# A first stage put in another order, and maxima banks that all use the same row halves

## The chip, the cores and the metric

The kernel runs as one program on all eight cores of one Trainium2 chip. Each core computes the output rows of a quarter of the queries of one of the two batches. The metric is the device time in microseconds of the slowest core, from launch to end; several executions are taken and the median is given.

## What is computed

```python
xn = layernorm(x)                                  # x: (2, 1024, 128) fp32
Q, K, V = heads(xn @ WQ), heads(xn @ WK), heads(xn @ WV)   # 16 heads of 8
score = Q @ K.T / sqrt(8) + causal_mask
p = exp(score - max(score)); p = p / sum(p)
attention = (p @ V) @ WO
dense = fp8(xn as bf16) @ fp8(kernel) * (s_in * s_k) + bias    # cast to bf16
out = x + attention + dense
```

## The kernel before

**Work of a core.** 256 queries (every fourth row of the sequence, so that the causal work is shared evenly) against 1,024 keys. The queries lie in 8 strips of 32 rows, the keys in 8 tiles of 128; strip s needs key tiles 0 to s. The 16 heads go in four groups of 4.

**Maxima first.** The softmax needs each row's maximum as a bias in the scores. So for each group the scores are first computed once only for their maxima, in 10 banks of PSUM (`A_BANKS`: pieces of column, strip, first tile, number of tiles; up to 512 columns). In a bank the four heads of the group take 32 partitions each. `max_scores` (L709) issues one matmul for each head and piece: 64 rows (contraction) by 32 columns (the strip), so that it uses a 64x32 piece of the 128x128 array, whose column is the head's and whose row half is `half_of(n)` (L722): `(n // 2 + i) % 2` for head n and bank i. So heads 0 and 1 of an even bank use rows 0 to 63 and heads 2 and 3 rows 64 to 127, and in an odd bank it is the other way round. Masks are added by small bf16 matmuls (L741). DVE reduces each bank to its maxima (L582, L578) and frees it (`bank_free`). Three banks are in the ring (`A_RING`), so PE waits for DVE to be done with the bank three units before.

**Group 0** works on fp32 queries and keys directly (`q_first`, made by DVE at L561 from `qk`, ACT's copy of the projections), since the split parts are not there yet. Each fp32 matmul leaves two records in the profile. **Groups 1 to 3** work on bf16 parts: ACT and POOL split `qk` into three bf16 parts (`cut_part` on ACT, `take_rest` and `take_low` on POOL), and DMAs spread their rows over `qt` (queries, `spread_queries`) and `kr` (keys, `spread_keys`, in two halves n = 0 and 1), six row sets each. Group 1's first bank waits for the first half of the keys and all queries (`wait_rows`, L704).

**Turn.** When a group's ten banks are reduced, DVE joins the maxima and splits them into three bf16 parts (L591 to L601), PE adds them transposed to the queries (`turn_max`, L745: L752 copies the queries, L760 adds the maxima; strips in `SWAPPED`, which were in odd banks, take theirs from the other half of the partitions), and ACT (DVE for the last group) writes the result to `qz`. Then `scores` (L792, masks L798), exponentials on ACT (L499) and `values` (L811) follow in 5 steps for each group. `plan()` writes out PE's order: pairs of maxima banks of the next group lie between the score and value steps of this one; after two banks of group 1 comes the turn of group 0. ACT, DVE and PE walk the same list.

**The first stage.** x arrives in three chunks: the queries (2 tiles), and two halves of the keys (4 tiles each). DVE takes the statistics in two lots (the first two chunks, then the last), ACT the square root (`take_std`), DVE the reciprocal (`take_rstd`) and the normalised tiles, of which POOL makes two (`POOL_TILES`: tile 5 and tile 9). PE transposes (`turn_x`, L666), ACT copies (`take_xnT`, L447), PE projects (`project`, L674; V by `project_v`, L682, 8 records for each half), ACT copies out (`take_qk` L452, `take_v` L464). On PE the third chunk's transposes and its projection both follow bank 1 of group 0, and both halves of V follow bank 7 (`SECOND_HALF + 1`). The banks 6 to 9 need the second half of the keys. After its first-stage work ACT loads the table of the exponential (L487). SP issues most of the spreading DMAs, ACT three of them.

**Dense product.** POOL quantises (25 small instructions) and PE multiplies after group 3's maxima.

Of the kernel before, what the change touches and what calls it, by code (L numbers as in the profile page):

```python
# [33 lines left out]
QT = SQ // 128  # L34
NT = KT + QT
# [16 lines left out]
HALF = 64  # L52
# [32 lines left out]
CHUNKS = [(0, QT), (QT, KT // 2), (QT + KT // 2, KT // 2)]  # L85
LOTS = [range(0, QT + KT // 2), range(QT + KT // 2, NT)]

POOL_TILES = [QT + 3, NT - 1]
CUTS = [slice(128 * first, 128 * (first + tiles)) for first, tiles in CHUNKS]


# [6 lines left out]

A_BANKS = [
    [(0, 7, 0, 4)], [(0, 6, 0, 4)], [(0, 4, 0, 4)], [(0, 5, 0, 4)], [(0, 3, 0, 4)], [(0, 2, 0, 3)],
    [(0, 7, 4, 4)], [(0, 6, 4, 3)], [(0, 0, 0, 1), (128, 4, 4, 1)], [(0, 1, 0, 2), (256, 5, 4, 2)],
]
SECOND_HALF = 6
SWAPPED = {s for i, pieces in enumerate(A_BANKS) if i % 2 for _, s, _, _ in pieces}

STEPS = [(0,), (7, 1), (6, 2), (5, 3), (4,)]  # L110
NSTEP = len(STEPS)
# [57 lines left out]
def layer_kernel(nc, xk, xq, w_in, wf, s_in, s_k, bias, consts_in, bits_in, out):  # L169
    ctx = ExitStack()  # L170
    with ctx:
# [136 lines left out]
        def spread_queries(eng, p):  # L308
            eng.wait_ge(part_ready[p], 1)
            for i in Q_TERMS[p]:  # L310
                eng.dma_start(qt[i:128:8, :, :].rearrange("p a t -> p (a t)"), parts[:, p, 0:SQ]).then_inc(q_loaded, 16)
# [17 lines left out]
        @block.sync  # L329
        def _(sp):  # L330

            load_x(sp, 0, xq)
            sp.dma_start(consts[:], consts_in).then_inc(consts_loaded, 16)
            load_x(sp, 2, xk[1])
            for n, w in enumerate((s_in, s_k)):
                sp.dma_start(scales[:, n:n + 1], w.rearrange("(a n) -> a n", a=1).broadcast_to([128, 1])).then_inc(f_loaded, 16)
            sp.dma_start(bias_sb[:], bias.rearrange("(a n) -> a n", a=1).broadcast_to([128, D])).then_inc(f_loaded, 16)
            sp.dma_start(wf_sb[:], wf).then_inc(f_loaded, 16)

            sp.wait_ge(qt_zero, 1)
            spread_queries(sp, 0)
            sp.wait_ge(rows_set, 1)
            spread_keys(sp, 0, 0)
            spread_queries(sp, 1)
            spread_keys(sp, 1, 0)
            spread_keys(sp, 0, 1)
            spread_queries(sp, 2)
            spread_keys(sp, 2, 0)  # L350

            sp.wait_ge(y_done, QT)
            sp.dma_start(out.rearrange("(t p) d -> p t d", p=128), y[:]).then_inc(stored, 16)
            sp.wait_ge(stored, 16)

        @block.gpsimd
        def _(pool):


            pool.memset(kr[:].rearrange("p n a t -> p (n a t)").bitcast(fp32), BF16_ONES).then_inc(rows_set, 1)  # L360
            pool.memset(max_parts[:].rearrange("p g s c -> p (g s c)").bitcast(fp32), 0.0).then_inc(max_zero, 1)
            pool.memset(vr[:, :, H * VC:], 1.0).then_inc(vr_set, 1)
            pool.memset(vr_heads[:, :, :, DK], 1.0).then_inc(vr_set, 1)
            pool.wait_ge(rstd_ready, 1)
            normalise_tile(pool, POOL_TILES[0]).then_inc(xn_ready_pool, 1)
            pool.wait_ge(rstd_ready, 2)
            normalise_tile(pool, POOL_TILES[1]).then_inc(xn_ready_pool, 1)

            def quantise(src, dst, n):


                w = src.shape[1]
                pool.tensor_scalar(f_a[:, 0:w], src, half_inverse[:, n:n + 1], FP8_TOP, ALU.mult, ALU.min)
                pool.drain()
                pool.tensor_scalar(f_a[:, 0:w], f_a[:, 0:w], -FP8_TOP, None, ALU.max)
                pool.drain()
                pool.tensor_copy(f8_big[:, 0:w], f_a[:, 0:w], saturate=False)
                pool.drain()
                pool.tensor_copy(f_c[:, 0:w], f8_big[:, 0:w])
                pool.drain()  # L380
                pool.tensor_scalar(f_b[:, 0:w], f_c[:, 0:w], -0.5, 0.5, ALU.max, ALU.min)
                pool.drain()
                pool.tensor_tensor(f_c[:, 0:w], f_c[:, 0:w], f_b[:, 0:w], ALU.subtract)
                pool.drain()
                pool.tensor_scalar(f_c[:, 0:w], f_c[:, 0:w], 2.0, None, ALU.mult)
                pool.drain()
                pool.tensor_scalar(f_a[:, 0:w], src, inverse[:, n:n + 1], 1.0, ALU.mult, ALU.min)
                pool.drain()
                pool.tensor_scalar(f_a[:, 0:w], f_a[:, 0:w], -1.0, None, ALU.max)
                pool.drain()  # L390
                pool.tensor_copy(f8_small[:, 0:w], f_a[:, 0:w], saturate=False)
                pool.drain()
                pool.tensor_tensor(f_c[:, 0:w], f_c[:, 0:w], f8_small[:, 0:w], ALU.add)
                pool.drain()
                pool.tensor_scalar(f_a[:, 0:w], f_c[:, 0:w], OVERFLOW, 0.0, ALU.mult, ALU.mult)
                pool.drain()
                return pool.tensor_tensor(dst, f_c[:, 0:w], f_a[:, 0:w], ALU.add)

            def take_rest(n):
                pool.wait_ge(part_ready[0], n + 1)
                pool.tensor_tensor(rest[:, CUTS[n]], qk[:, CUTS[n]], parts[:, 0, CUTS[n]], ALU.subtract).then_inc(rest_ready, 1)

            def take_low(n):
                pool.wait_ge(part_ready[1], n + 1)
                pool.tensor_tensor(parts[:, 2, CUTS[n]], rest[:, CUTS[n]], parts[:, 1, CUTS[n]], ALU.subtract  # L407
                                   ).then_inc(part_ready[2], 1)

            take_rest(0)  # L410
            take_rest(1)
            take_low(0)
            take_low(1)
            take_rest(2)
            take_low(2)

            pool.wait_ge(f_loaded, 64)
            pool.wait_ge(factors_ready, 3)
            quantise(wf_sb[:], w_fp8[:], 1).then_inc(w_quantised, 1)
            pool.wait_ge(xnT_ready, 1)  # L420
            pool.tensor_copy(f_x[:], xnT[:, 0:SQ])
            pool.drain()
            quantise(f_x[:], x_fp8[:], 0).then_inc(x_quantised, 1)
            pool.wait_ge(bank_free, FREED[UNIT_AT["dense", 0]])
            pool.tensor_tensor(dense_bias[:], dense[:], bias_sb[:].unsqueeze(1).broadcast_to([128, QT, D]),  # L425
                               ALU.add).then_inc(bias_added, 1)

        @block.scalar
        def _(act):
# [37 lines left out]
            take_std(0)  # L467
            take_xnT(0)
            take_xnT(1)
            take_qk(0)  # L470
            take_std(1)
            cut_part(0, 0)
            take_qk(1)
            cut_part(0, 1)
            take_xnT(2)
            cut_part(1, 0)
            cut_part(1, 1)
            take_qk(2)
            cut_part(0, 2)
            act.wait_ge(vr_set, 2)  # L480
            take_v(0)
            cut_part(1, 2)
            spread_keys(act, 1, 1)
            take_v(1)
            spread_keys(act, 2, 1)

            act.activation(warm[:], eps[:], ACT.Exp).then_inc(table_loaded, 1)  # L487

# [29 lines left out]
        def _(dve):  # L518
# [36 lines left out]
            take_moments(1)  # L555


            dve.wait_ge(consts_loaded, 16)
            dve.wait_ge(qk_ready, 1)
            for a in range(J // 2):  # L560
                last = dve.tensor_scalar(q_first[:, a, :], qk[:, 0:SQ], const("heads")[:, a:a + 1], None, ALU.mult)  # L561
            last.then_inc(q_first_ready, 1)
            take_rstd(1)
            normalise(1, LOTS[1])


            dve.wait_ge(f_loaded, 64)
# [84 lines left out]
        def _(pe):  # L652
# [56 lines left out]
            def max_scores(g, i):  # L709
# [10 lines left out]


                def half_of(n):  # L722
                    h = (n // 2 + i) % 2
                    return slice(HALF * h, HALF * (h + 1))

                for m, (col, s, first, tiles) in enumerate(pieces):
# [18 lines left out]
            def turn_max(g):  # L745

                u = UNIT_AT["turn", g]
                wait_bank(u)
                pe.wait_ge(q_loaded, 16 * TERMS)
                for h in range(2):  # L750
                    half = slice(HALF * h, HALF * (h + 1))
                    pe.matmul(ps_a[half, u % A_RING, :], ident[:, half],  # L752
                              qt[:, 2 * g:2 * g + 2, :].rearrange("p a (s r) -> p s a r", s=NS), start=True, stop=False,
                              skip_group_check=True)
                pe.wait_ge(max_ready, g + 1)
                for s in range(NS):
                    for h in range(2):
                        half = slice(HALF * h, HALF * (h + 1))
                        source = slice(HALF * (1 - h), HALF * (2 - h)) if s in SWAPPED else half
                        last = pe.matmul(ps_a[half, u % A_RING, HALF * s:HALF * (s + 1)], max_parts[:, g, s, :], ident[:, source],  # L760
                                         start=False, stop=(s == NS - 1), skip_group_check=True)
                last.then_inc(bank_ready, 1)

# [62 lines left out]
            for op in PLAN:  # L826
                if op[0] == "A":
                    max_scores(op[1], op[2])
                    if op == ("A", 0, 1):
                        turn_x(2)  # L830
                        project(2)
                    if op == ("A", 0, SECOND_HALF + 1):
                        project_v(0)
                        project_v(1)
                elif op[0] == "turn":
                    turn_max(op[1])
# [84 lines left out]
```

## Time and profile before

| | us |
|---|---|
| three runs: median (lowest to highest) | 67.18 (66.28 to 67.53) |
| profiled execution: whole time | 66.41 |
| its span on the slowest core, core 7 | 64.8 |
| spans of the eight cores | 63.6 to 64.8 |
| PE busy with matmuls, core 7 | 52.3 (81%) |
| DVE busy | 38.3 (59%) |
| ACT busy | 32.4 (50%) |
| POOL busy | 29.4 (45%) |

The span is the time from a core's first to its last instruction; the profiled execution's time is that and what lies around it. Matmuls are pipelined: a record lasts until its last result is written, and the next can begin before that, so it is the distance between starts that tells how fast PE streams. A busy share of 81% doesn't mean that PE is the limit at every moment: which engine sets the pace must be read stage by stage, from what each waits for.

### The profile page before, as it was taken

Reading aid. Unit: us, or ns where it says so; the run is one execution under the profiler, and the core shown is the slowest. Engines: PE = TensorE matmul, PEld = TensorE weight load, DVE = VectorE, ACT = ScalarE, POOL = GpSimd, SP = SyncE. Lnnn points to the kernel's source line nnn. Section 1 sums busy time; section 2 is a strip of 40 time slices with the busy share of each in tenths; the row PEclk is TensorE's granted clock in tenths of the full one; section 3 lists DMA queues with packets and bytes.
Section 4 is the critical chain, followed back from the end, with each engine's and each line's share of the span. In section 5 each row is a group of like instructions: output and inputs, shape, how many; then the busy total and the mean of one; then the engine's idle time right before and its main releaser. Section 6 shows DMA issues by size and latency. Waiting matters only on the chain.

```text
span 64.8 us, 2544 instructions; the slowest of 8 cores (63.6 to 64.8 us)
## 1 busy us (share of the span) xinstructions
PE 52.3 (81%) x950; PEld 27.6 (43%) x950; DVE 38.3 (59%) x116; ACT 32.4 (50%) x49; POOL 29.4 (45%) x44
## 2 busy tenths in 40 slices
PE   0999885949899965899787999978979999995430
PEld 0333350332249833248245565515446757552310
DVE  2556978760876168979699298997557720220230
ACT  0171167366301558247623669462638689982300
POOL 4996503929610387876877979860000400000000
PEclk9999999999999999657999999999999999999997
DMA  0698510346573653000000000000000000000002
GB/s 0 153 192 185 149 30 0 90 118 169 138 199 82 173 157 105 10 0 5 0 10 5 0 10 0 0 0 10 0 0 10 0 5 10 0 0 0 10 0 81
DMA packets 4460, 3.41 MB, mean 53 GB/s; under 512 B 992, under 2 KB 4192, under 8 KB 4448
## 3 DMA queue, kind: packets, MB, share of 16 engines
q1 hardware_dynamic: 3440, 2.23, 14.4%
q10 hardware_dynamic: 1008, 1.02, 5.4%
q8 instruction: 8, 0.13, 0.8%
q14 instruction: 4, 0.03, 0.2%
HBM read 1.15 MB, written 0.13 MB: 20 GB/s over the span
## 4 chain that ended last, share of the span: by engine, by line
PE 58%; DVE 16%; issue 11%; DMA 4%; ACT 4%; DVEq 1%; ACTq 0%
PE ps L735 17%; PE ps L811 13%; PE ps L792 9%; DVE half_max L582 5%; DMA xs<-xq 4%; PE ps L674 3%; PE ps L682 3%; PE ps L741 3%; PE ps L666 2%; DVE stats L530 2%; ACT xnT L447 2%; DVE xn L302 2%; PE ps L770 2%; PE ps L752 2%; PE ps L798 1%
## 5 line engine op out<-in xcount | busy, mean ns | idle before, releaser
L582 DVE TENSOR_REDUCE half_max<-ps 128x1 f32<-128x512 f32 (+1 forms) x32 | 19.6, 652 | 6.9 <-PE ps L735 3.7
L499 ACT ACTIVATE probs<-ps 128x1024 f32<-128x1024 f32 (+1 forms) x20 | 18.2, 937 | 7.1 <-PE ps L798 6.9
L811 PE MATMUL ps<-probs,vr 128*32 128x256 f32 (+7 forms) x256 | 11.6, 293 | 0.0
L735 PE MATMUL ps<-kr,qt 64*32 64x512 bf16 (+3 forms) x144 | 9.1, 358 | 2.0 <-DVE half_max L582 1.1
L792 PE MATMUL ps<-qz,kr 64*128 64x256 bf16 (+7 forms) x128 | 8.0, 233 | 0.1
L735 PE MATMUL ps<-qk,q_first 64*32 64x512 f32 (+3 forms) x96 | 6.7, 490 | 1.1 <-ACT qk L452 0.8
L656 PE MATMUL ps<-idle 128*128 128x512 bf16 x14 | 5.4, 564 | 1.6 <-DVE idle L519 1.6
L741 PE MATMUL ps<-bits 64*32 64x128 bf16 x128 | 6.0, 231 | 0.5 <-issue 0.5
L735 PEld LDWEIGHTS ps<-kr,qt 64*32 64x32 bf16 x144 | 3.2, 91 | 6.9 <-issue 6.6
L578 DVE TENSOR_REDUCE half_max<-ps 128x2 f32<-128x256 f32 (+1 forms) x8 | 4.2, 557 | 3.2 <-PE ps L741 3.1
L811 PEld LDWEIGHTS ps<-probs,vr 128*32 128x32 f32 x256 | 4.7, 109 | 1.7 <-issue 0.3
L407 POOL TENSOR_TENSOR parts<-rest,parts 128x512 bf16<-128x512 f32 (+1 forms) x3 | 2.9, 996 | 5.2 <-ACT parts L460 5.2
L792 PEld LDWEIGHTS ps<-qz,kr 64*128 64x128 bf16 x128 | 3.1, 95 | 4.3 <-issue 4.0
L634 DVE RECIPROCAL sums_inverse<-ps 128x8 f32<-128x8 f32 x4 | 0.8, 205 | 6.8 <-PE ps L770 6.7
L798 PE MATMUL ps<-bits 64*128 64x64 bf16 x64 | 4.4, 195 | 0.0
L741 PEld LDWEIGHTS ps<-bits 64*32 64x32 bf16 x128 | 3.5, 98 | 1.7 <-issue 1.6
L735 PEld LDWEIGHTS ps<-qk,q_first 64*32 64x32 f32 x96 | 2.2, 105 | 4.2 <-issue 3.8
L425 POOL TENSOR_TENSOR dense_bias<-dense,bias_sb 128x256 bf16<-128x256 bf16 x1 | 0.7, 669 | 7.3 <-DVE dense L629 7.3
L464 ACT ACTIVATE vr<-ps 128x512 f32<-128x512 f32 x2 | 1.2, 600 | 5.5 <-PE ps L682 4.1
L656 PEld LDWEIGHTS ps<-idle 128*128 128x128 bf16 x14 | 1.8, 134 | 4.7 <-issue 4.5
L674 PE MATMUL ps<-xnT,w_sb 128*128 128x512 f32 (+1 forms) x6 | 2.9, 558 | 1.1 <-ACT xnT L447 1.1
L360 POOL MEMSET kr<- 128x4096 f32 x1 | 3.5, 3512 | 0.4 <-POOLq L858 0.4
(78 smaller groups left out, 74.5 us busy)
## 6 DMA issues: line engine op xcount, KB each, us to landing
kr<-parts SPq DMA_DIRECT2D x9, 128.0 KB, 2.6
qt<-parts SPq DMA_DIRECT2D x6, 64.0 KB, 2.0
kr<-parts ACTq DMA_DIRECT2D x3, 128.0 KB, 2.3
xs<-xk ACTq DMA_DIRECT2D x1, 256.0 KB, 3.1
w_sb<-w_in ACTq DMA_DIRECT2D x2, 128.0 KB, 5.8
xs<-xk SPq DMA_DIRECT2D x1, 256.0 KB, 5.9
xs<-xq SPq DMA_DIRECT2D x1, 128.0 KB, 2.9
out<-y SPq DMA_DIRECT2D x1, 128.0 KB, 2.0
```

Of the source, the lines that this page charges most:

```text
L360: pool.memset(kr[:].rearrange("p n a t -> p (n a t)").bitcast(fp32), BF16_ONES).then_inc(rows_set, 1)
L407: pool.tensor_tensor(parts[:, 2, CUTS[n]], rest[:, CUTS[n]], parts[:, 1, CUTS[n]], ALU.subtract).then_inc(part_ready[2], 1)
L499: act.activation(probs[:, n % P_RING, :].rearrange("p (b c) -> p b c", b=2)[:, :, 0:used], ps_scores[:, n % S_RING, :, 0:used], ACT.Exp, s ...
L578: return dve.tensor_reduce(flat[:, ends[0]:ends[1] + 1:ends[1] - ends[0]], bank[:, 0:2 * 128 * pieces[0][3]].rearrange("p (u k) -> p u k", ...
L582: last = dve.tensor_reduce(flat[:, at:at + 1], bank[:, col:col + 128 * tiles], AX.X, ALU.max, negate=True)
L656: pe.matmul(ps[:, 7, :], idle[:, 0:128], idle[:], start=True, stop=True)
L674: pe.matmul(proj(n), w_sb[:, min(n, 1), :], xnT[:, first * 128:(first + tiles) * 128], start=True, stop=True).then_inc(projected, 1)
L735: last = pe.matmul(bank[STRIP * n:STRIP * (n + 1), col:col + tiles * 128], queries, keys, start=(m == 0), stop=not masked and m == len(pie ...
L741: last = pe.matmul(bank[STRIP * n:STRIP * (n + 1), col:col + 128], strip_eye[rows, 0:STRIP], mask[rows, :], start=False, stop=col == maske ...
L792: pe.matmul(banks[:, h, at:at + width(t)], tile_keys(2 * g + a, t)[rows], qz[rows, 2 * g + a, STRIP * t:SQ], start=(at == 0), stop=False, ...
L798: last = pe.matmul(banks[:, h, col:col + 2 * width(t)].rearrange("p (a q) -> p a q", a=2)[:, :, 0:STRIP], mask[rows, :], strip_eye[rows, 0 ...
L811: last = pe.matmul(ps_out[32 * j:32 * j + 32, STRIP * t:SQ], vr[:, t, VC * (J * g + j):VC * (J * g + j) + VW], probs[:, n % P_RING, at:at ...
```

## The change

On PE the transposes of the third chunk stay behind bank 1, but its projection now follows bank 2, and the second half of V follows bank 9. The second row of the standard deviations is taken ahead of the first `qk` copy on ACT, and DVE normalises two tiles of the last lot ahead of `q_first`; tile 9 goes from POOL to DVE. The order of ACT's splits, and of the spreading DMAs on SP and ACT, is new: the queries of part 1 are issued by ACT, the last keys of part 2 by SP, and SP issues all of the first half of the keys before any of the second. And no bank exchanges the row halves: `half_of` no longer depends on the bank, so `SWAPPED` is gone.

```diff
-POOL_TILES = [QT + 3, NT - 1]
+POOL_TILES = [QT + 3]
...
-SWAPPED = {s for i, pieces in enumerate(A_BANKS) if i % 2 for _, s, _, _ in pieces}
...
             spread_queries(sp, 0)
             sp.wait_ge(rows_set, 1)
             spread_keys(sp, 0, 0)
-            spread_queries(sp, 1)
             spread_keys(sp, 1, 0)
-            spread_keys(sp, 0, 1)
             spread_queries(sp, 2)
             spread_keys(sp, 2, 0)
+            spread_keys(sp, 0, 1)
+            spread_keys(sp, 2, 1)
...
-            pool.wait_ge(rstd_ready, 2)
-            normalise_tile(pool, POOL_TILES[1]).then_inc(xn_ready_pool, 1)
...
             take_std(0)
             take_xnT(0)
             take_xnT(1)
+            take_std(1)
             take_qk(0)
-            take_std(1)
             cut_part(0, 0)
             take_qk(1)
             cut_part(0, 1)
+            cut_part(1, 0)
+            act.wait_ge(qt_zero, 1)
+            spread_queries(act, 1)
             take_xnT(2)
-            cut_part(1, 0)
             cut_part(1, 1)
             take_qk(2)
             cut_part(0, 2)
+            cut_part(1, 2)
+            spread_keys(act, 1, 1)
             act.wait_ge(vr_set, 2)
             take_v(0)
-            cut_part(1, 2)
-            spread_keys(act, 1, 1)
             take_v(1)
-            spread_keys(act, 2, 1)
...
+            take_rstd(1)
+            normalise(1, LOTS[1][0:2])
             dve.wait_ge(consts_loaded, 16)
             dve.wait_ge(qk_ready, 1)
             for a in range(J // 2):
                 last = dve.tensor_scalar(q_first[:, a, :], qk[:, 0:SQ], const("heads")[:, a:a + 1], None, ALU.mult)
             last.then_inc(q_first_ready, 1)
-            take_rstd(1)
-            normalise(1, LOTS[1])
+            normalise(1, LOTS[1][2:])
...
                 def half_of(n):
-                    h = (n // 2 + i) % 2
+                    h = n // 2
                     return slice(HALF * h, HALF * (h + 1))
...
-                        source = slice(HALF * (1 - h), HALF * (2 - h)) if s in SWAPPED else half
-                        last = pe.matmul(ps_a[half, u % A_RING, HALF * s:HALF * (s + 1)], max_parts[:, g, s, :], ident[:, source],
+                        last = pe.matmul(ps_a[half, u % A_RING, HALF * s:HALF * (s + 1)], max_parts[:, g, s, :], ident[:, half],
...
                     if op == ("A", 0, 1):
                         turn_x(2)
+                    if op == ("A", 0, 2):
                         project(2)
                     if op == ("A", 0, SECOND_HALF + 1):
                         project_v(0)
+                    if op == ("A", 0, len(A_BANKS) - 1):
                         project_v(1)
```

## Rows read from the trace of the kernel before

**Rows 1.** The page, part 4: shares of the chain that ended last, by line

```profile
PE ps L735 17%; PE ps L811 13%; PE ps L792 9%; DVE half_max L582 5%; DMA xs<-xq 4%; PE ps L674 3%; PE ps L682 3%; PE ps L741 3%; PE ps L666 2%; DVE stats L530 2%; ACT xnT L447 2%; DVE xn L302 2%; PE ps L770 2%; PE ps L752 2%; PE ps L798 1%
```

**Rows 2.** PE in time: start, length, line, operation, count [idle before <-releaser]; short windows

```profile
11.47 0.63 PE L735 MATMUL ps<-qk,q_first 64*32 64x512 f32 x4 [0.84 <-ACT qk L452]
...
15.25 0.66 PE L735 MATMUL ps<-qk,q_first 64*32 64x512 f32 x8
...
15.70 0.64 PE L735 MATMUL ps<-qk,q_first 64*32 64x512 f32 x8
...
16.13 0.61 PE L735 MATMUL ps<-qk,q_first 64*32 64x512 f32 x4
...
16.56 0.61 PE L735 MATMUL ps<-qk,q_first 64*32 64x512 f32 x4
```

**Rows 3.** PE in order of time, core 7, 12 to 26 us

```profile
12.73 0.66 PE L666 MATMUL ps<-consts,xn 128*128 128x128 f32 x4
14.22 1.10 PE L674 MATMUL ps<-xnT,w_sb 128*128 128x512 f32 x2 [0.84 <-ACT xnT L447]
...
17.50 1.23 PE L735 MATMUL ps<-qk,q_first 64*32 64x384 f32 x12 [0.28 <-issue]
...
19.53 2.05 PE L682 MATMUL ps<-w_sb,xnT 128*128 128x128 f32 x16
...
22.76 0.32 PE L741 MATMUL ps<-bits 64*32 64x128 bf16 x8
23.53 0.55 PE L735 MATMUL ps<-kr,qt 64*32 64x512 bf16 x8 [0.45 <-DMA kr<-parts]
...
25.16 0.44 PE L760 MATMUL ps<-bits,max_parts 128*64 128x64 bf16 x16 [0.62 <-DVE max_parts L601]
```

**Rows 4.** DVE in order of time, core 7, same columns

```profile
9.89 0.62 DVE L561 TENSOR_SCALAR q_first<-qk,consts 128x256 f32<-128x256 f32 x2 [0.50 <-ACT qk L452]
...
10.70 1.01 DVE L302 TENSOR_SCALAR xn<-xs,moments,rstd 128x128 f32<-128x128 f32 x3
...
23.19 0.69 DVE L578 TENSOR_REDUCE half_max<-ps 128x2 f32<-128x512 f32 x1 [0.39 <-PE ps L741]
...
24.92 3.80 DVE L582 TENSOR_REDUCE half_max<-ps 128x1 f32<-128x512 f32 x6
...
31.84 0.69 DVE L582 TENSOR_REDUCE half_max<-ps 128x1 f32<-128x512 f32 x1 [0.56 <-PE ps L735]
...
36.97 0.69 DVE L582 TENSOR_REDUCE half_max<-ps 128x1 f32<-128x512 f32 x1 [1.18 <-PE ps L741]
```

**Rows 5.** PE in short windows: a bf16 pair of group 2, value matmuls of group 3

```profile
36.40 0.40 PE L735 MATMUL ps<-kr,qt 64*32 64x512 bf16 x8
...
55.07 0.42 PE L811 MATMUL ps<-probs,vr 128*32 128x256 f32 x4
...
55.31 0.40 PE L811 MATMUL ps<-probs,vr 128*32 128x256 f32 x4
```

**Rows 6.** ACT in order of time, core 7 (ACTq: its queue issues DMAs)

```profile
9.68 0.29 ACT L442 ACTIVATE std<-moments,eps 128x4 f32<-128x4 f32 x1
...
13.48 0.60 ACT L447 ACTIVATE xnT<-ps 128x512 f32<-128x512 f32 x1 [1.43 <-PE ps L666]
...
21.98 1.22 ACTq L317 DMA_DIRECT2D kr<-parts  x2
...
23.95 1.28 ACT L487 ACT_TABLE_LOAD   x1
...
25.70 0.60 ACT L509 ACTIVATE qz<-ps 128x512 bf16<-128x512 f32 x1 [0.25 <-PE ps L760]
```

**Rows 7.** POOL and SP's queue in time; the page, part 6: key DMAs, us to landing

```profile
11.60 1.79 POOL L403 TENSOR_TENSOR rest<-qk,parts 128x256 f32<-128x256 f32 x2
...
16.19 4.14 SPq L317 DMA_DIRECT2D kr<-parts  x5
...
kr<-parts SPq DMA_DIRECT2D x9, 128.0 KB, 2.6
```

## The prediction

> **What bounds the kernel now.** I read the chain that ended last first. Its largest line is PE's L735, the scores for the maxima, at 17%; the three largest are all PE's [rows 1]. Then I read, engine by engine, the order of time from 9 to 32 us, since every edit of the order lies there. There PE sets the pace. From the first bank of maxima at 11.47 us [rows 2] to the last of group 0, whose masks end at 22.76 + 0.32 = 23.08 us, it stands still only three times: 0.84 us ahead of project(2), which waits for ACT's copy of xnT; 0.28 us at 17.50 ("issue" in the row; the bank it wants is one that DVE is only just done with); and 0.45 us at 23.53 for the last keys to land [rows 3]. Behind that, DVE takes the last bank (0.69 us from 23.19) and makes the bias parts, which are complete about 25.0, and only then can PE's turn (L760, 25.16, after waiting 0.62 for L601) go on [rows 3, 4]. From 24.92 DVE is the pace setter for six banks in a row; later the two alternate: DVE stands 0.56 us before 31.84 and 1.18 us before 36.97, each time for PE [rows 4].
>
> **What the swapped halves do.** Banks 2 and 3 of group 0 show it (counted from 0). Eight matmul records begin together at 15.25 and eight more at 15.70, and both banks are complete at 16.34; bank 4, which runs alone, has four records at 16.13 and four at 16.56 [rows 2]. One pass over 512 columns of fp32 thus takes 0.43 us whether one bank or two stream, and a bank is two passes. The four matmuls of a bank sit in four 64x32 pieces of the array. With the exchange, an odd bank uses the other four pieces, and streams beside the even one. Without it both want the same four, and can only follow one another: 0.86 us each. In bf16 it is the same: at 36.40 one row holds eight records, both banks of the pair (6 and 7 of a group), over within 0.40 us [rows 5].
>
> **The new first stage, step by step.** Times are core 7's, whose span is 64.8 us.
> - Start. std(1) now stands ahead of qk(0) on ACT: one instruction of 0.29 us, of which the next overlaps about 0.1 (my estimate) [rows 6]. qk(0) comes 0.2 us later, and with it the first spread DMAs. On DVE two tiles of xn (0.3 us each, from 1.01 for three) now precede q_first (0.62): about 10.05 + 0.6 + 0.6 = 11.3 us [rows 4]. Bank 0 also waits for the first keys, ACT's qk, and these set its start at 11.47 [rows 2], so it starts as before. Cover: under 0.1 us; if it is gone, the start slips by what is missing. The tile that POOL gave up costs DVE 0.3 us ahead of its first reduction, when PE is what it waits for anyway.
> - Banks 0 and 1: 4 x 0.43 = 1.72 to 13.19 (with the exchange PE was at the transposes after 12.73 - 11.47 = 1.26). Transposes from 13.31; bank 2 follows 0.59 later (0.66 less its tail, plus the change of array shape), at 13.90, in what used to be the wait for xnT. It streams 0.86 to 14.76. xnT(2) on ACT can start when the transposes are done, 14.0, and takes 0.60. ACT has by then the new query DMAs behind it: their part is ready at about 12.4 (POOL, whose second tile is gone, starts the subtractions a microsecond before the 11.60 of before, and ACT's cast stands right behind that of the keys), and two issues at 0.61 each end at 13.65 [rows 6, 7]. Cover 0.3 us. project(2) starts at 14.89 and hands over after 1.03 (14.22 to 15.25): bank 3 at 15.92. Before, banks 2 and 3 were both done streaming at 16.13; now bank 3 is at 16.78. So this filling-in buys 0.84 and the lost pairs cost more.
> - Banks 4 to 7, alone: 0.93 + 0.71 + 0.93 + 0.71 (384 columns are three quarters of 0.86; 0.07 for each mask) to 20.06. V projection 0, half of 2.05 [rows 3] plus 0.2 for the changes of shape, to 21.26. Bank 8 (four passes over 128 columns, a quarter of 0.43 each): 4 x 0.11 + 0.11 = 0.55; bank 9: 0.86 + 0.12. Its last mask ends about 22.93.
> - So the last bank of group 0 is ready 0.15 us earlier than the 23.08 of before. The sum: moving half of V behind it -1.0, the filled wait -0.84, the stall on DVE gone -0.3, extra shape changes +0.2, and lost pairing +1.8 (0.57 at banks 0 and 1; 0.86 at 2 and 3; about 0.3 at 4 to 7; 0.1 at 8 and 9).
> - V projection 1 then runs 22.87 to 23.87 while DVE works on the last bank. Group 1's first bank starts at 23.96, later than 23.53, but DVE's bias parts are ready at 24.87 (0.15 before the 25.0) and DVE has a bank waiting. The DMA wait disappears: on SP the last issues stood behind five of 0.83 us each from 16.19; now the first half's ten SP issues come ahead of all of the second half's, the last of them done at about 18.3 (two keys of 0.83, a query of 0.6 and a key of 0.83 from 15.2, when ACT's second cast is ready), landing 2.6 later at 20.9 [rows 7]. Cover 3 us, so the ACT and SP sharing is worth nothing beyond that 0.45. The second half of the keys lands about 24, needed at 28.
> - What is late next: ACT copies V 1 at 24.05 to 24.65, then loads its exponential table (1.28), so it can write qz from 26.15 and not from 25.70 [rows 6]. The fifth bank of group 1 needs the bank that qz frees; PE gets to it at 26.9 instead of 26.48, ready 27.3, just when DVE, 0.15 us earlier than before, is done with the fourth. The gain of 0.15 us is spent there. I take zero for the whole first stage; bounds -0.45 (DVE's chain sets everything, and bank 0 starts no later) and +0.5 (ACT's delay of 0.45 passes through).
>
> **The later groups.** The order there is unchanged; only pairs cost. Where PE waits for DVE to free banks, a second bank that comes 0.2 us later is not missed. It is missed where DVE is idle behind PE, once in each of groups 1 to 3: the stretch from banks 6 and 7, over a score step and a value step, to 8 and 9 and the next bank [rows 4, 5]. Bank 7 starts a bf16 pass of 512 later, half of 0.43, 0.22 us with the mask. Banks 8 and 9 (four short passes and masks) overlap partly now: 0.11 us. 3 x 0.33 = 1.0 us. Nothing behind it absorbs the third, since PE leads to the end. Bounds: 0.4, if one group's share is hidden and only the first pair counts; 1.3, if each second bank waits for its weights too, 0.1 us each.
>
> Here a rule of the Trainium skill can be weighed. The rows first: value matmuls that use the same four array pieces twice start at 55.07 and 55.31, 0.24 us apart, for two passes' worth of 256 columns (0.21 us), so weights for the second go in beside the first stream and 0.03 us is left over [rows 5]. The Trainium skill, "TensorE: Matmul & The Clock Gate", Part 3, says that LDWEIGHTS overlaps with matmuls in flight only when the row group differs. By that rule same-half banks would pay each load besides, and the sum would be the last rival's below; the rows say otherwise, and I go by the rows.
>
> **Sum.** 0 + 1.0: span 65.8 us. The profiled execution took 66.41 us for a span of 64.8; the median of the three is 67.18, 0.8 above it. I put the change on the median: 67.18 + 1.0 = 68.2 us. Range of this case: 67.18 + (0.4 - 0.45) to 67.18 + (1.3 + 0.5), 67.1 to 69.0.
>
> **Rivals.**
> - The reordering wins. If banks of the same halves did not follow one another, bank 9 would be ready at 21.2 instead of 23.08, and the path would go by V 1, table load and qz at about 24.3, 1.4 us earlier: 65.8 us. For it: each moved piece really leaves the path. Against: 16.13 to 16.56, where passes on one piece queue at full length [rows 2]. It decides if the lost pairing costs under 0.5 us in the first stage.
> - The later pairs are hidden, since DVE paces most of that time, and the first stage gives its 0.15 to 0.45: 66.9 us. Against: the 1.18 us in which DVE stands for exactly this stretch [rows 4].
> - ACT becomes the bound at the hand-over. The query DMAs delay xnT(2), or the V 1 copy with its table load behind it delays qz by more than I have: +0.3 for each beside 1.0 and what hangs on them, 68.9 us. For it: my covers are 0.3 and about 0.05 us.
> - Weights are not loaded beside a stream on the same rows. 0.1 us for each of 20 passes in the first stage and of about six banks later: 68.2 + 2.6 = 70.8 us. Against: the 0.24 us above. (By the skill's rule named there; the rows disagree.)
>
> **How the numbers follow.** Likeliest 0.60, reordering wins 0.08, later pairs hidden 0.14, ACT bound 0.14, weights serial 0.04. About 2%, 1.3 us either way, is what can be told from no change: 65.8 and 68.5 us. Slower: 0.04 + 0.14 + a fifth of the likeliest = 0.30. Faster: most of the reordering's 0.08, so 0.07. Within: 0.63. The range leaves out the reordering's win, the serial weights and the thin ends of the rest, some 0.18: 66.6 to 69.3.
>
> **What would show it.** In the new profile banks 0 and 1 should take 1.7 us up to the transposes; no row near 16 us should hold eight records of two banks; bank 9's masks should end near 22.9, group 1's first bank should start near 24.0 with no DMA ahead of it; qz near 26.2; DVE's wait in the middle of group 2 should be 1.4 us instead of 1.18. A bank 9 at 22 us or before would refute the first sum, and unchanged waits of DVE the second.

## The result, and the profile after

The changed kernel takes 67.56 us (67.44 to 67.80, 4 runs) where the kernel before takes 67.13: ratio 1.0131, 95% interval 1.0085 to 1.0178. A second comparison, beside other kernels, gave 1.0047 (0.9986 to 1.0109), an interval that takes in no change at all. So it is slower by something between 0.3 and 0.9 us, less than the 2% that I had put down as telling. Some executions of either kernel fall in a slower state, with a lower granted clock on one die: ratios leave them out and medians don't, which is why a ratio here is not the quotient of the two medians (1.0064 for the first).

To compare two executions, the start has to be taken out: the first statistics on DVE begin when the queries land, at 3.8 to 5.0 us depending on the core. The table counts from there and gives the median over the eight cores of each profiled execution, worked out from the traces.

| us from the first statistics, median of the cores | before | after | difference |
|---|---|---|---|
| q_first complete | 6.47 | 7.68 | +1.21 |
| bank 0 of group 0 starts | 7.44 | 7.94 | +0.50 |
| last bank of group 0 ready | 19.05 | 19.46 | +0.41 |
| first bank of group 1 reduced | 21.58 | 22.08 | +0.50 |
| qz of group 0 complete | 22.27 | 23.24 | +0.97 |
| bank 6 of group 2 ready | 32.55 | 33.01 | +0.46 |
| first bank of group 3 ready | 35.16 | 35.91 | +0.75 |
| turn of group 2 ready | 40.33 | 40.71 | +0.38 |
| end | 60.02 | 60.48 | +0.46 |

The metric goes by the slowest core, and there the two executions lie further apart: 60.74 (core 7) before, 61.65 (core 2) after, the other cores of the changed kernel ending between 60.24 and 60.64. What holds core 2 up from group 1 on was not looked into.

The page of the changed kernel, its first line and part 4, by line (the slowest core, core 2). L732 is the L735 of before; other lines have moved by one to four as well.

```profile
span 66.2 us, 2545 instructions; the slowest of 8 cores (64.4 to 66.2 us)
...
PE ps L732 19%; PE ps L807 14%; PE ps L788 8%; DMA xs<-xq 5%; PE ps L679 3%; DVE half_max L579 3%; DVE stats L526 3%; PE ps L738 3%; DVE xn L299 2%; PE ps L766 2%; PE ps L749 2%; PE ps L671 2%; DVE q_first L559 2%; DVE moments L532 1%; ACT L483 1%
```

The maxima's matmuls rose from 17% to 19% of the chain, and three names are new in it: DVE's q_first, ACT's table load (L483) and, at 1%, the moments. For the order of time I show core 7 again, whose first statistics start at 4.01 us, as they did at 4.04 before, so that times can be compared as they stand. PE in order of time, from the timeline (start, length, line, operation, count, idle time before it and what ended it), answering to [rows 2] and [rows 3]:

```profile
12.07 1.92 PE L732 MATMUL ps<-qk,q_first 64*32 64x512 f32 x16 [1.46 <-DVE q_first L559]
13.92 0.66 PE L663 MATMUL ps<-consts,xn 128*128 128x128 f32 x4
14.51 1.06 PE L732 MATMUL ps<-qk,q_first 64*32 64x512 f32 x8
15.50 1.12 PE L671 MATMUL ps<-xnT,w_sb 128*128 128x512 f32 x2
...
23.30 0.29 PE L738 MATMUL ps<-bits 64*32 64x128 bf16 x8
23.52 1.16 PE L679 MATMUL ps<-w_sb,xnT 128*128 128x128 f32 x8
24.61 0.61 PE L732 MATMUL ps<-kr,qt 64*32 64x512 bf16 x8
25.15 0.41 PE L749 MATMUL ps<-qt,bits 128*64 128x512 bf16 x2
25.78 0.44 PE L756 MATMUL ps<-bits,max_parts 128*64 128x64 bf16 x16 [0.22 <-DVE max_parts L598]
```

Banks 0 and 1 take 13.92 - 12.07 = 1.85 us up to the transposes (1.26 before). The waits for xnT and for the keys are gone, as no row between carries one. But the stage starts 0.6 us later on this core (12.07 against 11.47), and the waiting is for q_first and no longer for ACT's keys. DVE and POOL there, answering to [rows 4]; the first two rows on q_first are the pair, and its second instruction alone:

```profile
10.28 0.60 DVE L299 TENSOR_SCALAR xn<-xs,moments,rstd 128x128 f32<-128x128 f32 x2
10.79 1.02 DVE L559 TENSOR_SCALAR q_first<-qk,consts 128x256 f32<-128x256 f32 x2
...
11.06 0.76 DVE L559 TENSOR_SCALAR q_first<-qk,consts 128x256 f32<-128x256 f32 x1
...
25.53 2.62 DVE L579 TENSOR_REDUCE half_max<-ps 128x1 f32<-128x512 f32 x4
...
37.34 1.15 DVE L579 TENSOR_REDUCE half_max<-ps 128x1 f32<-128x512 f32 x2 [1.17 <-PE ps L738]
38.82 1.02 DVE L575 TENSOR_REDUCE half_max<-ps 128x2 f32<-128x256 f32 x2 [0.33 <-PE ps L738]
...
10.81 0.85 POOL L398 TENSOR_TENSOR rest<-qk,parts 128x256 f32<-128x256 f32 x1 [3.20 <-ACT parts L455]
```

q_first takes 1.02 us where it took 0.62. It comes to lie beside POOL's first subtraction, 10.81 to 11.66, and its second instruction stands until that is over. And DVE's wait in the middle of group 2 is what it was (1.17, against 1.18 in [rows 4]), though I had expected it to grow. It stands ahead of bank 6, so the pair of banks 6 and 7 comes behind it. What the lost pair costs shows one row later: DVE now waits 0.33 us for bank 8. Before, it went on to bank 8 without a wait (core 7, the row behind the reductions that begin at 36.97):

```profile
38.23 1.02 DVE L578 TENSOR_REDUCE half_max<-ps 128x2 f32<-128x256 f32 x2
```

ACT and the DMA issues of SP, answering to [rows 6] and [rows 7]:

```profile
12.41 1.22 ACTq L308 DMA_DIRECT2D qt<-parts  x2
14.67 0.60 ACT L442 ACTIVATE xnT<-ps 128x512 f32<-128x512 f32 x1 [2.34 <-PE ps L663]
...
25.40 1.28 ACT L483 ACT_TABLE_LOAD   x1
...
26.80 0.58 ACT L505 ACTIVATE qz<-ps 128x512 bf16<-128x512 f32 x1
...
12.76 4.26 SPq L314 DMA_DIRECT2D kr<-parts  x5
...
17.76 4.38 SPq L314 DMA_DIRECT2D kr<-parts  x5
```

The query DMAs are issued by 13.63 and xnT waits for PE, not for them. The table load ends at 26.68 and qz follows, 1.1 us later than the 25.70 of before.

### The profile page after: what moved, and what is told of

It reads as the page before. It is cut to its first block, busy times and chain, and to the rows that moved or that the text cites. A ratio compares the mean times of both kernels' runs of the same rounds, so it can differ in the third digit from the quotient of the medians.

```text
span 66.2 us, 2545 instructions; the slowest of 8 cores (64.4 to 66.2 us)
## 1 busy us (share of the span) xinstructions
PE 54.7 (83%) x950; PEld 27.7 (42%) x950; DVE 39.0 (59%) x117; ACT 32.5 (49%) x49; POOL 28.8 (44%) x43
## 3 DMA queue, kind: packets, MB, share of 16 engines
q10 hardware_dynamic: 1152, 1.02, 6.6%
## 4 chain that ended last, share of the span: by engine, by line
PE 57%; DVE 17%; issue 10%; ACT 5%; DMA 5%; DVEq 1%; ACTq 0%
PE ps L732 19%; PE ps L807 14%; PE ps L788 8%; DMA xs<-xq 5%; PE ps L679 3%; DVE half_max L579 3%; DVE stats L526 3%; PE ps L738 3%; DVE xn L299 2%; PE ps L766 2%; PE ps L749 2%; PE ps L671 2%; DVE q_first L559 2%; DVE moments L532 1%; ACT L483 1%
## 5 line engine op out<-in xcount | busy, mean ns | idle before, releaser
L732 PE MATMUL ps<-kr,qt 64*32 64x512 bf16 (+3 forms) x144 | 10.0, 328 | 1.2 <-DVE half_max L579 0.9
L732 PE MATMUL ps<-qk,q_first 64*32 64x512 f32 (+3 forms) x96 | 8.8, 486 | 1.3 <-DVE q_first L559 1.3
L732 PEld LDWEIGHTS ps<-kr,qt 64*32 64x32 bf16 x144 | 3.2, 90 | 7.0 <-issue 6.1
L398 POOL TENSOR_TENSOR rest<-qk,parts 128x512 f32<-128x512 f32 (+1 forms) x3 | 3.2, 1057 | 4.8 <-ACT parts L455 4.8
L732 PEld LDWEIGHTS ps<-qk,q_first 64*32 64x32 f32 x96 | 2.4, 106 | 5.3 <-issue 5.1
L442 ACT ACTIVATE xnT<-ps 128x512 f32<-128x512 f32 (+1 forms) x3 | 1.6, 526 | 4.3 <-PE ps L663 4.3
```

The costliest lines, as they stand in the source:

```text
L732: last = pe.matmul(bank[STRIP * n:STRIP * (n + 1), col:col + tiles * 128], queries, keys, start=(m == 0), stop=not masked and m == len(pie ...
```

## The experiments

Ratios are to the kernel before on the same chip, with 95% intervals. Gains in single stages are from the traces, medians of the eight cores, counted from the first statistics as in the table above.

**The exchange back in all groups.** The order stays new; `SWAPPED` is defined again as before, here and in the next two.

```diff
-                    h = n // 2
+                    h = (n // 2 + i) % 2
...
+                        source = slice(HALF * (1 - h), HALF * (2 - h)) if s in SWAPPED else half
-                        last = pe.matmul(ps_a[half, u % A_RING, HALF * s:HALF * (s + 1)], max_parts[:, g, s, :], ident[:, half],
+                        last = pe.matmul(ps_a[half, u % A_RING, HALF * s:HALF * (s + 1)], max_parts[:, g, s, :], ident[:, source],
```

> The changed kernel with the exchange of row halves put back in all groups (half_of by bank, SWAPPED in the turn); its new order stays. Theory A (banks on the same pieces of the array follow one another): banks 0 and 1 of group 0 take 1.26 us up to the transposes instead of 1.85, banks 3 and 4 begin together, the last bank of group 0 is ready 1.5 to 1.9 us earlier, qz 1.5 or more earlier, and groups 2 and 3 lose 0.2 to 0.3 us each less: the time falls by 1.8 to 2.4 us, to 65.2 to 65.8, below the kernel before as well. Theory B (the pairing is worth little, and the changed kernel is slower only through its late q_first): it falls by under 0.5 us.

Measured: 0.987 (0.979 to 0.995). Last bank of group 0 at 18.17 instead of 19.46, end at 59.59 instead of 60.48. PE on its core 3, in order of time:

```profile
12.10 1.32 PE L733 MATMUL ps<-qk,q_first 64*32 64x512 f32 x16 [1.33 <-DVE q_first L560]
13.36 0.66 PE L664 MATMUL ps<-consts,xn 128*128 128x128 f32 x4
...
18.24 1.12 PE L733 MATMUL ps<-qk,q_first 64*32 64x512 f32 x12 [0.49 <-DVE half_max L580]
...
24.79 0.44 PE L758 MATMUL ps<-bits,max_parts 128*64 128x64 bf16 x16 [0.68 <-DVE max_parts L599]
```

Banks 0 and 1 are back to 1.26 us, with q_first as late as in the changed kernel. The stage gains 1.29 us and not the 1.5 to 1.9 that I expected, since PE now runs into DVE: it stands 0.49 us on a bank that DVE still holds. Behind the stage it waits 0.68 instead of 0.22 us for the bias parts, and more of the gain goes. Theory A holds, its size was too large (the end 0.9 us earlier, where I had 1.8 or more); theory B, under 0.5 us, is out.

**The exchange back in group 0 alone.**

```diff
-                    h = n // 2
+                    h = (n // 2 + (i if g == 0 else 0)) % 2
...
+                        source = slice(HALF * (1 - h), HALF * (2 - h)) if s in SWAPPED and g == 0 else half
```

> The changed kernel with the exchange put back in group 0 alone. Theory A: the first stage is that of the exchange everywhere (last bank of group 0 ready 1.5 to 1.9 us earlier), while from the turn of group 1 on each pair costs what it costs in the changed kernel: 0.4 to 0.6 us slower than with the exchange in all groups, 65.7 to 66.3. Rival (the bf16 pairs cost nothing, DVE hides them all): the same time as with the exchange in all groups.

Measured: 0.986 (0.979 to 0.993), no different from the exchange everywhere. But the pairs do cost something where I had said, only not for long. A bf16 pair of group 2, PE in short order of time, first with the exchange in all groups, then with it in group 0 alone (core 3 of each):

```profile
35.51 0.40 PE L733 MATMUL ps<-kr,qt 64*32 64x512 bf16 x8
```

```profile
36.23 0.40 PE L733 MATMUL ps<-kr,qt 64*32 64x512 bf16 x4
...
36.52 0.33 PE L733 MATMUL ps<-kr,qt 64*32 64x384 bf16 x4
```

Eight records in one go against four and four, 0.29 us apart (the first bank's stream and its mask). From bank 6 of group 2 to the first bank of group 3 the one takes 2.62 us, the other 2.89. At the turn of group 2 both stand at 39.72 and 39.73: DVE, which reduces without a pause from there, has swallowed it.

**The exchange back in groups 1 to 3 alone.**

```diff
-                    h = n // 2
+                    h = (n // 2 + (i if g > 0 else 0)) % 2
...
+                        source = slice(HALF * (1 - h), HALF * (2 - h)) if s in SWAPPED and g > 0 else half
```

> The changed kernel with the exchange put back in groups 1 to 3 alone; group 0 keeps the same halves. Theory A as predicted (each of these groups loses 0.33 us): 1.0 us faster than the changed kernel, ratio near 0.99 to the kernel before. Rival, after the run with the exchange in group 0 alone: banks 6 to the next group's first bank are 0.2 to 0.3 us shorter in group 2, but DVE has given that back by the next turn, and group 1 never had it; under 0.3 us in all.

Measured: 1.0054 (0.998 to 1.013); the changed kernel itself had 1.0131 and 1.0047. The traces decide more sharply: group 2's stretch is 2.61 us, and 2.90 in the changed kernel, but the turn of group 2 comes at 40.71 in both, and the end at 60.53 and 60.48. My 1.0 us for the later groups was not there.

**q_first ahead of all tiles.** The changed kernel, DVE's order as before.

```diff
-            take_rstd(1)
-            normalise(1, LOTS[1][0:2])
             dve.wait_ge(consts_loaded, 16)
...
             last.then_inc(q_first_ready, 1)
-            normalise(1, LOTS[1][2:])
+            take_rstd(1)
+            normalise(1, LOTS[1])
```

> The changed kernel with q_first made ahead of all tiles of the last lot on DVE, as in the kernel before. Theory C (q_first is late because its second instruction, 0.76 us instead of 0.35, stands while POOL runs the first subtraction): it is made before POOL starts, takes 0.35 us each, bank 0 of group 0 starts 0.4 to 0.6 us earlier against the first statistics, and all behind it: 0.4 to 0.6 us off, 67.0. Rival (what comes later absorbs it, as ACT's table load does): under 0.2 us off.

Measured: 0.992 (0.985 to 0.999). Bank 0 starts at 7.43 again (7.94), the last bank of group 0 is ready at 18.96 (19.46), the end is at 60.12 (60.48). (On core 3 alone bank 0 came at 8.14.) The 0.5 us carries through the stage, and 0.36 of it to the end; between two executions of the changed kernel the end differs by 0.15, so this last figure is rough.

**POOL waits for q_first.** DVE's order as in the changed kernel.

```diff
+            pool.wait_ge(q_first_ready, 1)
             take_rest(0)
```

> The changed kernel, DVE's order kept, but POOL waits for q_first before its first subtraction. Theory C (POOL's instruction holds DVE's up): q_first's second instruction falls from 0.76 to 0.35 us though two tiles of xn still precede it, and bank 0 starts 0.4 us earlier: 0.3 to 0.5 us off, 67.1. Rival (the two tiles alone make q_first late, and POOL is only the bystander): the long instruction stays and nothing is gained, or POOL's later start costs as much in the splits.

Measured: 1.0074 (1.001 to 1.013), not faster than the changed kernel. DVE, POOL and ACT on its core 7, from the timeline:

```profile
11.27 0.61 DVE L560 TENSOR_SCALAR q_first<-qk,consts 128x256 f32<-128x256 f32 x2
11.79 1.11 DVE L299 TENSOR_SCALAR xn<-xs,moments,rstd 128x128 f32<-128x128 f32 x2
...
12.08 1.85 POOL L398 TENSOR_TENSOR rest<-qk,parts 128x256 f32<-128x256 f32 x2 [4.01 <-DVE q_first L560]
...
13.41 2.42 ACTq L308 DMA_DIRECT2D qt<-parts  x2
15.94 0.60 ACT L443 ACTIVATE xnT<-ps 128x512 f32<-128x512 f32 x1 [2.61 <-issue]
```

q_first is back to 0.61 us, with two tiles still ahead of it, so POOL's instruction was the cause. The hold-up has gone to the next DVE instructions: the two xn tiles behind q_first, beside POOL's subtraction now, take 1.11 us, and 0.60 when POOL rests (10.28 above). (The Trainium skill, "SBUF — State Buffer", section "Who interferes with whom", says that DVE's copies, casts and tensor_scalar can, in their fast modes, take a port pair that DVE shares with GpSimd, exclusively for a whole instruction, and that whoever comes second stands. The trace agrees: in the changed kernel the stretched instruction, 11.06 + 0.76, ends 0.16 us after POOL's, 10.81 + 0.85.) Bank 0 starts 0.42 us earlier for it, and yet the last bank of group 0 is 0.40 us later than in the changed kernel (19.86). The loss is ACT's: its splits come later, its two query DMAs take 2.42 us to issue instead of 1.22, and xnT(2), queued behind them, starts at 15.94 and not when PE is ready. The second issue took 1.3 to 1.9 us on seven of the eight cores; on core 3, where it took 0.59, group 1's first bank started at 20.20 us from the first statistics, earlier than the 20.48 of the changed kernel. This is the mechanism of the rival "ACT becomes the bound"; in the changed kernel it does not bind, as ACT's issues end at 13.63 and xnT(2) starts only at 14.67, when PE is ready.

**The changed kernel again**, unedited.

> The changed kernel once more, unedited, beside the other kernels of this set, so that they are compared on one chip. Both theories: the ratio to the kernel before that was measured first, 1.0131, within its interval (1.009 to 1.018), and a last bank of group 0 about 0.4 us later than before, counted from the first statistics.

Measured: 1.0047 (0.9986 to 1.0109), below the first interval in its middle and overlapping it. Its trace is the first one's to 0.02 us at every step up to qz, and ends at 60.63.

**The kernel before without the exchange.**

```diff
-                    h = (n // 2 + i) % 2
+                    h = n // 2
...
-                        source = slice(HALF * (1 - h), HALF * (2 - h)) if s in SWAPPED else half
+                        source = slice(HALF * (1 - h), HALF * (2 - h)) if False else half
```

> The kernel before with the exchange of row halves taken out and nothing else. Theory A (same-half banks follow one another): the last bank of group 0 comes 1.3 to 1.8 us later, groups 2 and 3 each lose up to 0.3 us of which DVE takes back most; 1.2 to 2.0 us slower, ratio 1.018 to 1.03. It also says what the reordering earns: the difference to the changed kernel. Theory B (pairing worth little): under 0.5 us slower.

Measured: 1.0249 (1.019 to 1.031). PE on its core 2:

```profile
11.87 1.92 PE L735 MATMUL ps<-qk,q_first 64*32 64x512 f32 x16 [0.84 <-ACT qk L452]
13.72 0.66 PE L666 MATMUL ps<-consts,xn 128*128 128x128 f32 x4
```

The start is that of before (7.44), banks 0 and 1 take 1.85 us as in the changed kernel, and the last bank comes at 20.61 instead of 19.05. The end is 62.01, 2.0 us later. So the change is two things of opposite sign: taking the exchange out costs 2.0 us in the old order, and the reordering gives 1.4 to 1.5 of them back (62.01 to 60.48 and 60.63). The two are not independent: with the exchange in place the same reordering gives 0.43 us (60.02 to 59.59), and in the new order the exchange is worth 0.9 us (60.48 to 59.59).

**Both losses undone.** The changed kernel with the exchange and with q_first first.

> The changed kernel with both losses undone: the exchange back in all groups, and q_first ahead of the last lot's tiles on DVE. If they are separate terms they add up: the exchange alone took 1.3 us off the last bank of group 0 and q_first alone 0.5, so that bank should be ready 1.8 us before that of the changed kernel (17.7 us after the first statistics), and the whole 1.3 to 1.6 us faster than it and about 1.0 faster than the kernel before: ratio 0.98 to 0.99. Rival (ACT's table load behind the second V copy, or DVE, sets the hand-over now): no better than the exchange alone.

Measured: 0.982 (0.978 to 0.987), 65.93 us, its six runs between 65.87 and 66.00. Last bank at 18.00, end at 59.39. That bank is 0.3 us later than the sum of the two terms (17.7): the exchange alone gains 1.29 us and both together 1.46. The 0.49 us on DVE isn't the reason, as it stands in both kernels. Counted from bank 0, the last bank lies 10.26 us behind with the exchange alone, and here 10.44 on five cores and 10.76 on three. Core 3, one of the five, ACT in order of time:

```profile
13.35 1.23 ACTq L309 DMA_DIRECT2D qt<-parts  x2
14.68 0.60 ACT L443 ACTIVATE xnT<-ps 128x512 f32<-128x512 f32 x1 [1.41 <-PE ps L663]
```

Bank 0 comes half a microsecond earlier and ACT's query issues don't. The transposes end at 14.29, the issues only at 14.58, so xnT(2) starts 0.39 us behind the transposes, against 0.09 with the exchange alone: the cover on that path is used up. On the three other cores (0, 2 and 7) PE also waits 0.31 us for a tile of xn from DVE.

**PE's new order alone, in the kernel before.**

```diff
                     if op == ("A", 0, 1):
                         turn_x(2)
+                    if op == ("A", 0, 2):
                         project(2)
                     if op == ("A", 0, SECOND_HALF + 1):
                         project_v(0)
+                    if op == ("A", 0, len(A_BANKS) - 1):
                         project_v(1)
```

> The kernel before, exchange and all, with PE's new order alone: projection of the third chunk behind bank 2, second half of V behind bank 9; DMAs, ACT, POOL and DVE as before. The last bank of group 0 should be ready 1.0 to 1.4 us earlier than before. If the old order of the spreading DMAs matters then, group 1's first bank waits for its last keys, which land 19.5 us after the first statistics whatever PE does, and the gain at the turn is 0.3 us or more short of the kernel with both losses undone. If the DMA order is worth nothing, it equals that kernel.

Measured: 66.77 us in the one execution that a ratio would take in, 67.96 to 68.78 in the five others, so there is no ratio. In the profiled execution, which is the first, the median core is the best of all kernels (end at 58.97, last bank at 17.69), but the worst ends at 60.49, where the worst of the kernel with both losses undone ends at 60.35. On five cores group 1's first bank waits for its keys, by 0.45 to 2.05 us. Core 0, PE in order of time:

```profile
25.45 0.54 PE L735 MATMUL ps<-kr,qt 64*32 64x512 bf16 x8 [2.05 <-DMA kr<-parts]
```

The stretches around it on the same core (length; busy time and count of PE, PEld, DVE, ACT, POOL; granted clock; DMA share and GB/s), and then one on core 2, where PE stood 0.19 us and not for the keys:

```profile
24.00:26.00 2.00, 0.55 (x10) 0.33 (x12) 0.23 (x2) 1.59 (x3) 1.41 (x5) 1.00 0.67 187
26.00:28.00 2.00, 1.97 (x31) 0.97 (x34) 1.72 (x3) 0.60 (x1) 1.52 (x4) 0.55 0.00 0
28.00:30.00 2.00, 1.97 (x47) 0.71 (x38) 1.89 (x4) 0.32 (x1) 1.56 (x4) 0.60 0.03 8
```

```profile
26.00:28.00 2.00, 1.92 (x50) 0.98 (x41) 1.95 (x4) 1.02 (x1) 1.52 (x4) 1.00 0.03 8
```

After the long wait core 0 runs at half clock, 1.2 GHz, for most of the next 4 us, and core 2 at 2.4 GHz. The keys are late on core 0, where two of SP's issues in front took 1.4 and 2.0 us. The first half of the keys lands 18.7 to 20.6 us behind the first statistics here, and 16.4 to 17.6 in the kernel with both losses undone, where no core waits for keys. So the new order of the DMAs, which I had priced at the 0.45 us of one wait, is probably worth more once PE is earlier. How much, no run shows: the two kernels also differ in ACT's and POOL's order.

**The table load earlier**, in the kernel with both losses undone.

```diff
             take_v(0)
+            act.activation(warm[:], eps[:], ACT.Exp).then_inc(table_loaded, 1)
             take_v(1)
-
-            act.activation(warm[:], eps[:], ACT.Exp).then_inc(table_loaded, 1)
```

> The changed kernel with the exchange back and q_first first, and ACT's table load ahead of its second V copy instead of behind it. Theory D (the table load behind V sets the hand-over): qz is complete 0.2 to 0.3 us earlier and the end follows. Rival (DVE, which reduces group 1's banks without a pause from the turn on, sets it): qz comes earlier, DVE's times and the end stay within 0.1 us of those without the edit, ratio 0.98.

Measured: 0.984 (0.979 to 0.988), 65.96 us: the same as without the edit. ACT on core 3, with the edit and without:

```profile
22.01 1.28 ACT L482 ACT_TABLE_LOAD   x1
...
25.79 0.60 ACT L505 ACTIVATE qz<-ps 128x512 bf16<-128x512 f32 x1 [1.20 <-PE ps L756]
```

```profile
24.60 1.28 ACT L484 ACT_TABLE_LOAD   x1
...
26.00 0.58 ACT L506 ACTIVATE qz<-ps 128x512 bf16<-128x512 f32 x1
```

qz comes 0.2 us nearer to the last bank of group 0 (3.58 us behind it instead of 3.79), and ACT now waits for PE there. DVE's first reduction in group 1 ends 2.88 us behind that bank in both. The late qz was covered by DVE, as I had taken it.

## Why the prediction came out as it did

The forecast was +1.0 us with "within 2%" as its likeliest class. The two ratios say +0.9 and +0.3, and the traces +0.46. The forecast's class and range hold, but it was not the sum of the terms that I gave: one term was missed and a larger one was oversized, with opposite signs. That they cancel in part is luck.

**Same halves follow one another: shown.** Banks 0 and 1 take 1.85 us up to the transposes with the same halves in either order, and 1.25 to 1.26 with exchanged ones. Taking the exchange out alone costs 1.56 us up to the last bank of group 0 (I had 1.8, less the stall on DVE of 0.3) and putting it back in the new order gains 1.29.

**The first stage's inner sum: right.** Counted from bank 0's start, the last bank came 0.09 us earlier than before; I had 0.15. Bank 2 lies 2.44 us behind bank 0 (I had 2.43), the projection 3.43 (3.42), group 1's first bank 12.54 (12.49), on core 7. The wait for the keys went, and the 2 us and more of cover on it was real.

**The start: wrong.** The step that failed is "q_first (0.62): about 10.05 + 0.6 + 0.6 = 11.3 us", with its cover of under 0.1. I took q_first's length from a stretch in which POOL was idle and moved it to one in which, by another line of the same diff, POOL now worked: I had used that earlier subtraction in the next bullet to date the query DMAs, and had not laid it beside DVE's instructions. Without POOL's instruction q_first is complete 7.26 us behind the first statistics, just as predicted (11.3 - 4.04), and with it at 7.68. Of the 0.50 us at bank 0 POOL's part is 0.42, as the run in which POOL waits shows. The rest, 0.08, is the two tiles: PE starts bank 0 0.26 us behind q_first, and the cover was smaller than that. The run with q_first ahead of all tiles takes both away (0.51).

**The hand-over to group 1: right.** qz is 0.47 us later than DVE's times are (0.97 against 0.50), I had 0.45 plus 0.15, and DVE covers it; moving the table load did not change the time.

**The later groups: wrong in size.** The term "3 x 0.33 = 1.0 us" measured 0.29 us in group 2 alone, about what I had for one group, then given back at the next turn. The 1.18 us on DVE, which I had taken as the sign that the loss passes through, stands ahead of bank 6 and says nothing of the pair behind it. It stayed as it was, which I had named as a refutation of this sum; the sum is refuted, but by what the next turn gives back. In group 1 the same stretch takes 2.79 us with the exchange and without it (the runs with the exchange everywhere and in group 0 alone): DVE set PE's pace there, so there was nothing to lose. In group 3 the stretch from bank 6 to bank 9 takes 2.06 us before and 2.12 after in the median of the cores, 1.79 and 1.98 on the quickest: 0.1 to 0.2 us, under a spread between cores (1.8 to 2.3 before, 2.0 to 2.5 after) whose cause was not looked into. My lower bound of 0.4 was the better value, and the rival "the later pairs are hidden" describes what happened, beside a first stage that lost where that rival had it gain.

**The other rivals.** "The reordering wins" fails on its condition, the lost pairing being 1.3 to 1.6 us and not under 0.5; the 1.4 us that it gives to the reordering is met only where there are no pairs at all (62.01 to 60.48 or 60.63). Its own case, pairs that cost nothing, comes nearest to the run with the exchange back in all groups, and there the reordering gives 0.43 us. "Weights are not loaded beside a stream" is refuted: 1.85 us for two banks of 0.86 and a change of shape leaves no room for 0.1 us a pass.

## What to carry to other kernels

Two edits that come in one change have to be priced with each other's new times: lay each moved instruction beside what the other engines now do in that stretch, DVE and GpSimd above all, because a duration read where the neighbour was idle isn't the duration where it works. A loss on an engine that waits for another at the next hand-over is given back there; price it only from the places where the other engine stands idle for it, group by group. The gains of two edits need not add up either: the reordering gave 1.4 us without the exchange and 0.43 with it. And look at the worst core, not only at the median: PE's new order alone gained 1.05 us at the median core (60.02 to 58.97) and 0.25 at the worst (60.74 to 60.49), in one execution of each kernel, in which both worst cores had a stretch at 1.2 GHz.

## What the runs showed that I had not expected

- One DMA issue on a queue engine takes 0.53 to 0.63 us as a rule, but among the row spreads of this stage some take 0.7 to 2.9 us (ACT's second query issue: 1.33 to 1.94 us on seven cores with POOL waiting; SP's: up to 2.86). The engine's next instruction stands behind it. What makes an issue long was not looked into.
- The pause of 2.05 us on PE for keys was followed by 1.2 GHz for most of the next 4 us; one of 0.19 us on another core of the same execution wasn't, and neither were two of 1.18 us. Yet core 7 of the kernel before, which my rows are from, falls to 1.2 GHz as well; its longest waits in the 5 us before are of 0.45 and 0.62 us, and no other core of that execution falls in mid-span. It is the slowest core of that execution. The row of 26 to 28 us has its clock at 0.63, the next at 0.52:

```profile
26.00:28.00 2.00, 1.80 (x28) 0.74 (x26) 1.93 (x4) 0.30 (x1) 1.52 (x4) 0.63 0.03 8
28.00:30.00 2.00, 2.00 (x54) 1.17 (x52) 1.63 (x4) 1.25 (x2) 1.56 (x4) 0.52 0.01 4
```

  So the length of one pause does not decide it in these traces.
- The best version is the new order with the old exchange and with q_first first: 65.93 us, ratio 0.982. Its six runs lie within 0.13 us, but those of the same kernel with the table load moved within 0.64, so the steadiness may be chance.
